# Attention in groups of four heads: queries' first half loaded a group and a half ahead, keys first, no maxima in the last group

**Profiler page.** One profiled execution on the slowest core, in us unless ns is written; L12 is line 12 of the kernel. 1 busy time (PEld: TensorE's weight loads), 2 busy tenths in 40 slices (PEclk: granted clock), 3 DMA queues, 4 the chain that ended last, 5 costly groups with the idle time before them and its releaser, 6 DMA issues. The chain is left out here.

```text
span 1369.4 us, 28380 instructions
## 1 busy us (share of the span) xinstructions
PE 1218.8 (89%) x8452; PEld 602.2 (44%) x8453; DVE 1037.2 (76%) x1564; ACT 751.7 (55%) x1568; POOL 538.1 (39%) x829
## 2 busy tenths in 40 slices
PE   5977848977899989989999899898989999997998
PEld 2543423322233333333333333333368787875665
DVE  6567768776698889888988898889845555554888
ACT  4534420665687778777877787778733333331000
POOL 6865734446523131313131313131047666673000
PEclk9998965787799999999999999999999999999999
DMA  6456414444431332233223321332167676663775
GB/s 211 152 161 209 160 58 140 167 141 156 125 84 64 93 102 63 71 94 102 66 71 91 102 74 65 90 103 71 56 186 229 213 215 207 208 198 119 224 231 176
DMA packets 120821, 183.10 MB, mean 134 GB/s; under 512 B 33629, under 2 KB 82173, under 8 KB 118718
## 3 DMA queue, kind: packets, MB, share of 16 engines
q1 hardware_dynamic: 105374, 139.89, 35.0%
q0 software_dynamic: 15360, 42.04, 9.1%
HBM read 101.04 MB, written 80.29 MB: 132 GB/s over the span
## 5 line engine op out<-in xcount | busy, mean ns | idle before, releaser
L998 DVE TENSOR_REDUCE mx<-pm 128x1 f32<-128x1024 f32 x536 | 652.9, 1224 | 109.3 <-PE pm L1048 108.9
L972 ACT ACTIVATE pr<-pst 128x512 f32<-128x512 f32 x1024 | 556.3, 596 | 217.6 <-PE pst L1065 174.5
L1048 PE MATMUL pm<-kt,qt 48*128 48x512 f32 x1072 | 423.4, 480 | 53.7 <-DMA qt<-s_q 38.0
L1065 PE MATMUL pst<-qt,kt 50*128 50x512 f32 x1024 | 398.3, 470 | 0.0
L1077 PE MATMUL po<-pr,vt 128*17 128x256 f32 x4096 | 339.7, 406 | 10.0 <-ACT osb L982 9.6
L1048 PEld LDWEIGHTS pm<-kt,qt 48*128 48x128 f32 x1072 | 171.7, 201 | 295.8 <-DVE mx L998 166.4
L890 POOL CAST mp<-mx 128x16 fp32r<-128x16 f32 x33 | 6.5, 197 | 429.0 <-DVE mx L998 429.0
L1228 POOL DMA_INDIRECT s_y<-ys_c,slot_c x144 | 140.0, 973 | 85.0 <-issue 46.9
L1077 PEld LDWEIGHTS po<-pr,vt 128*17 128x17 f32 x4096 | 69.8, 97 | 210.8 <-issue 139.1
L1065 PEld LDWEIGHTS pst<-qt,kt 50*128 50x128 f32 x1024 | 161.2, 196 | 1.2 <-ACT pr L972 1.2
L1305 PE MATMUL c_pG<-w13s,xt_c 128*128 x576 | 149.3, 382 | 0.1
(11 more groups left out here) (191 smaller groups left out, 1210.9 us busy)
## 6 DMA issues: line engine op xcount, KB each, us to landing
xg<-s_xg SPq DMA_DIRECT2D x144, 128.5 KB
yg<-s_y SPq DMA_DIRECT2D x32, 512.0 KB, 3.8
kt<-s_k SPq DMA_DIRECT2D x34, 256.0 KB
qt<-s_q SPq DMA_DIRECT2D x68, 128.0 KB
s_q<-stg SPq DMA_DIRECT2D x32, 256.0 KB
s_k<-stg SPq DMA_DIRECT2D x32, 256.0 KB
s_o<-osb SPq DMA_DIRECT2D x32, 256.0 KB, 2.0
vt<-s_v SPq DMA_DIRECT2D x17, 272.0 KB, 11.2
```

Of the source, the lines that this page charges most:

```text
L972: nc.scalar.activation(pr[:, (k % 2) * 4 + ORDER[i], :], pst[bank(gg, k, i)][:, :], ACT.Exp, scale=SCALE).then_inc(exp_ok, 1)
L998: nc.vector.tensor_reduce(mx[:, half, col:col + 1], pm[slot][:, :, :].rearrange("p a n -> p (a n)"), AX.X, ALU.max).then_inc(mx_free, 1)
L1048: mm = pe.matmul(pm[slot][:, kk, :], qt[buf][rows, half, pair, qi * P:(qi + 1) * P], kt[buf][rows, pair, kk * 512:(kk + 1) * 512], start=T ...
L1065: pe.matmul(pst[bank(buf, k, i)][:, :], kt[buf][rows, pair, kc * P:(kc + 1) * P], qt[buf][rows, half, pair, :], start=True, stop=True)\
```

**Old kernel.**

| what | value |
|---|---|
| median of 3 runs | 1374.53 us (1374.37 to 1380.82) |
| profiled execution | 1371.08 us, span 1369.4 us, mean granted clock 0.923 |
| PE busy | 1218.8 us (89%) |
| DVE busy | 1037.2 us (76%) |
| ACT busy | 751.7 us (55%) |
| POOL busy | 538.1 us (39%) |

**Task.**

```python
xn = layernorm(x)
q, k, v = heads(xn @ W_qkv + b_qkv)                 # (4, 16, 1024, 16) each
q, k = rope(q), rope(k)
attn = softmax(einsum('bhqd,bhkd->bhqk', q, k) * scale)
attn_out = einsum('bhqk,bhkd->bhqd', attn, v) @ W_out + b_out
out = x + attn_out + moe(xn)                        # top 4 of 16 experts, 2 shared
```

**Change tried.** Loads: in each group SyncE issues the keys of the next group first, then the second half of its queries, then the values. The first half of the queries is no longer among them: it is issued amid a group, once all score products of quads 0 to 7 are done, for the group after the next, into the half of the buffer that they have left, ahead of the store of the first half's output and of the row of maxima. Both still count on the semaphore `qk_in`. In the last group the maxima that belonged to group 0 anew (quads 4 to 15: 24 tasks, with their row) are not computed, and their loads, waits and splits are left out with them; to this end SyncE's and VectorE's loops have their last round written out.

```diff
--- before.py
+++ after.py
@@ -96,6 +96,14 @@
     emit(0)
     with eng.Fori(1, n) as j:
         emit(j)
+
+
+def rounds_last(eng, n, emit):
+
+    emit(0)
+    with eng.Fori(1, n - 1) as j:
+        emit(j)
+    emit(n - 1)
 
 
 def steps(eng, n, per, total, work):
@@ -225,7 +233,9 @@
                     for i in range(2):
                         sp.wait_ge(st_out[i], STORES * 16)
                         sp.wait_ge(v_out[i], TPB // 2 * 16)
-                    load_operands(sp, s_q, s_k, first["qt"], first["kt"][0], 0, first["qk_in"], first["late_in"])
+                    load_keys(sp, s_k, first["kt"][0], 0, first["qk_in"])
+                    load_queries(sp, s_q, first["qt"], 0, 0, first["qk_in"])
+                    load_queries(sp, s_q, first["qt"], 1, 0, first["late_in"])
                     load_values(sp, s_v, first["vt"], 0, 0, first["v_in"])
 
             def store_parts(k, t, b):
@@ -709,20 +719,28 @@
 K_RUNS = [(0, 2, 1), (0, 1, 1)]
 
 
-def load_operands(eng, s_q, s_k, qt, kt, gi, done, late):
-
-    for src, dst, runs, done in ((s_k, kt, K_RUNS, done), (s_q[0], qt[:, 0, :, :], Q_RUNS, done),
-                                 (s_q[1], qt[:, 1, :, :], Q_RUNS, late)):
-        for par in range(2):
-            row = par * LANE
-            for part, count, rep in runs:
-                heads = bass.ds(gi % 4 * HG + par * HG // 2, HG // 2)
-                parts = src[bass.ds(gi // 4, 1), part:part + count, :, heads, :].rearrange("b a d h t -> (b a) d (h t)")
-                if rep > 1:
-                    parts = parts.to_broadcast([rep, D, parts.shape[2]])
-                end = row + count * rep * D
-                eng.dma_start(dst[row:end].bitcast(F32), parts).then_inc(done, 16)
-                row = end
+def load_rows_of(eng, src, dst, runs, gi, done):
+
+    for par in range(2):
+        row = par * LANE
+        for part, count, rep in runs:
+            heads = bass.ds(gi % 4 * HG + par * HG // 2, HG // 2)
+            parts = src[bass.ds(gi // 4, 1), part:part + count, :, heads, :].rearrange("b a d h t -> (b a) d (h t)")
+            if rep > 1:
+                parts = parts.to_broadcast([rep, D, parts.shape[2]])
+            end = row + count * rep * D
+            eng.dma_start(dst[row:end].bitcast(F32), parts).then_inc(done, 16)
+            row = end
+
+
+def load_keys(eng, s_k, kt, gi, done):
+
+    load_rows_of(eng, s_k, kt, K_RUNS, gi, done)
+
+
+def load_queries(eng, s_q, qt, half, gi, done):
+
+    load_rows_of(eng, s_q[half], qt[:, half, :, :], Q_RUNS, gi, done)
 
 
 def load_values(eng, s_v, vt, j, gg, done):
@@ -783,9 +801,14 @@
 
 
 
-        def uses(k):
+        def final(g):
+            return isinstance(g, int) and g == NG - 1
+
+        def uses(k, g=0):
             tasks = [(AHEAD + 2 * k + i) % 32 for i in range(2)]
             more = {ROWS1: ["rows"], ROWS0: ["rows"]}.get(k, [])
+            if final(g) and k >= SWITCH:
+                return more if k == ROWS1 else []
             return tasks + more
         FIRST = AHEAD + 1
         FIRST_ROWS = 18
@@ -798,10 +821,6 @@
 
         @block.sync
         def _(sp):
-            def load(buf, gi):
-
-                load_operands(sp, s_q, s_k, qt[buf], kt[buf], gi, qk_in[buf], late_in[buf])
-
             def load_v(buf, j, gg):
                 load_values(sp, s_v, vt[buf], j, gg, v_in[buf])
 
@@ -819,7 +838,9 @@
                 dst = s_o[bass.ds((j % 2) * 2 * HG + gg * HG, HG), :, bass.ds((j // 2) * T + half * QH, QH)]
                 sp.dma_start(dst.rearrange("h w t -> (h w) t"), osb[:, half, :]).then_inc(o_out[half], 16)
 
-            load(1, 1)
+            load_keys(sp, s_k, kt[1], 1, qk_in[1])
+            load_queries(sp, s_q, qt[1], 0, 1, qk_in[1])
+            load_queries(sp, s_q, qt[1], 1, 1, late_in[1])
             load_v(1, 0, 1)
             store_half(sp, s_q, s_k, first["stg"], B - 1, 0, first["st_out"][0])
             rows(FIRST_ROWS, 0, 0)
@@ -835,18 +856,24 @@
                     g = j * 2 + gg
                     if not (isinstance(g, int) and g == 0):
                         sp.wait_ge(st_ok, g * 64)
-                        load(1 - gg, (g + 1) % NG)
-                        sp.wait_ge(pv_ok, 2 * g * QUADS)
-                        load_v(1 - gg, (j + gg) % (NG // 2), 1 - gg)
+                        if not final(g):
+                            load_keys(sp, s_k, kt[1 - gg], g + 1, qk_in[1 - gg])
+                            load_queries(sp, s_q, qt[1 - gg], 1, g + 1, late_in[1 - gg])
+                            sp.wait_ge(pv_ok, 2 * g * QUADS)
+                            load_v(1 - gg, j + gg, 1 - gg)
                     if gg == 1:
                         store(2 * g - 1, 1, j, 0)
                     elif not (isinstance(j, int) and j == 0):
                         store(2 * g - 1, 1, j - 1, 1)
-                    rows(place(g, ROWS1, 2), 1, gg)
-                    if isinstance(g, int):
+                    rows(place(g, ROWS1, len(uses(ROWS1, g)) - 1), 1, gg)
+                    if isinstance(g, int) and g < 2:
                         weights(g)
+                    if not (isinstance(g, int) and g >= NG - 2):
+                        sp.wait_ge(st_ok, g * 64 + 32)
+                        load_queries(sp, s_q, qt[gg], 0, g + 2, qk_in[gg])
                     store(2 * g, 0, j, gg)
-                    rows(place(g, ROWS0, 2), 0, 1 - gg)
+                    if not final(g):
+                        rows(place(g, ROWS0, 2), 0, 1 - gg)
 
             def weights(g):
 
@@ -865,13 +892,12 @@
                 sp.dma_start(keep["b_out"][:], b_out.rearrange("(a c) -> a c", a=1).to_broadcast([P, C]))\
                     .then_inc(w_in, 16)
 
-            rounds(sp, NG // 2, body)
+            rounds_last(sp, NG // 2, body)
             for i in range(2):
                 sp.wait_ge(plan_out[i], 64 * NT // 2)
             for k in range(FIRST_XG):
                 load_slots(sp, s_xg, keep, k, k)
             store(2 * NG - 1, 1, NG // 2 - 1, 1)
-            sp.wait_ge(mrow_in[0], 32 * (NG + 1))
             sp.wait_ge(eid_in, 32)
 
         @block.gpsimd
@@ -940,7 +966,8 @@
                             tiles = []
                         for tile in tiles[:2]:
                             fetch(*tile)
-                        split(2 * g + 2 - half, half, place(g, SWITCH - 1 if half else SWITCH + 7, 1))
+                        if half or not final(g):
+                            split(2 * g + 2 - half, half, place(g, SWITCH - 1 if half else SWITCH + 7, 1))
                         if isinstance(j, int) and j == 0 and i < 2:
                             if i == 0:
                                 wait_alone(pool, keep_ok, 2, passed)
@@ -1018,11 +1045,11 @@
                 for gg in range(2):
                     g = j * 2 + gg
                     for k in range(QUADS):
-                        if k in (SWITCH, SWITCH + 8):
+                        if k == SWITCH or k == SWITCH + 8 and not final(g):
                             need(dve, mp_ok, 2 * g + 1 + k // 8)
-                        if isinstance(j, int) and gg == 0 and k == 3:
+                        if isinstance(j, int) and j == 0 and gg == 0 and k == 3:
                             plan_tiles(nc, planned, plan, sums_ok, eid_ok, pads_ok, inside_ok)
-                        for i, what in enumerate(uses(k)):
+                        for i, what in enumerate(uses(k, g)):
                             use = place(g, k, i)
                             slot = (FIRST + before[k] + i) % 2
                             if what == "rows":
@@ -1030,7 +1057,7 @@
                                 maxrows(use, slot, half, g if half else g + 1)
                             else:
                                 maximum(use, slot, what)
-            rounds(dve, NG // 2, body)
+            rounds_last(dve, NG // 2, body)
 
         @block.tensor
         def _(pe):
@@ -1098,17 +1125,18 @@
                     g = j * 2 + gg
                     for k in range(QUADS):
                         q = g * QUADS + k
-                        if k == SWITCH:
+                        if k == SWITCH and not final(g):
                             pe.wait_ge(qk_in[1 - gg], LOAD * (j + 1 + gg))
-                        if k == SWITCH + 8:
+                        if k == SWITCH + 8 and not final(g):
                             pe.wait_ge(late_in[1 - gg], LATE * (j + 1 + gg))
                         mbuf = gg if k < SWITCH else 1 - gg
-                        us = uses(k)
+                        us = uses(k, g)
                         slots = [(FIRST + before[k] + i) % 2 for i in range(len(us))]
 
                         for m in range(2):
                             for kk in range(2):
-                                max_half(mbuf, us[m], slots[m], place(g, k, m), kk)
+                                if len(us) > 1:
+                                    max_half(mbuf, us[m], slots[m], place(g, k, m), kk)
```

(5 more changed lines are left out.)

**Effect.** New time over old: 0.958, so faster.

| what | before | changed |
|---|---|---|
| median | 1374.45 us (1374.34 to 1380.82) | 1316.71 us (1314.02 to 1318.17) |
| ratio of the times | 1 | 0.958 (95% interval 0.955 to 0.961) |
| profiled execution | 1371.08 us, span 1369.4 us | 1316.27 us, span 1313.5 us |
| mean granted clock | 0.923 | 0.947 |
| PE / DVE / ACT / POOL busy | 1218.8 / 1037.2 / 751.7 / 538.1 us | 1190.5 / 1006.7 / 751.9 / 537.8 us |

The change takes 57.7 us off, 4.2%. The time lies in the predicted range, 11.7 us above the 1305 us forecast.

What follows compares the result with a forecast made beforehand. TensorE was taken to set the attention's pace, VectorE and ScalarE close behind. Fifteen waits at 4.7 us give about 70 us, the last group's maxima under 1 us more: 1305 us, between 1296 and 1334.

Steps and rivals of the forecast that it cites:

- The wait goes: At quad 4 of each group: keys, two thirds of the bytes, land after about 8.3 us, 1.9 us early; no wait.
- Each wait costs more than itself: Behind each quad 4 wait the granted clock stands at 0.51 for about 7 us, losing some 2.8 us.
- what one wait costs: Per quad 4 wait: 2.5 us waiting plus 2.8 us slow clock, 5.3 us; counted at 4.7 us.
- The 2.8: Loss in 7 slow us: ScalarE takes 6 exponentials instead of 11.7, less 0.6 us for the turned row.
- The cross-check on a group of 44.8 us: One whole group: 64 exponentials at 0.6 us are 38.4, rows and output copies about 1.3, plus one wait's 5.3 us.
- fifteen waits, all worth the same: Quad 4 waits, the second group's included: 15 at 4.7 us each, about 70 us gained.
- The last group loses 24 maxima ... under 1 us: Last group: 24 maxima go, but exponentials still need 2.4 us a quad, so the gain is under 1 us.
- The feared fall of the clock: Last group: more idle TensorE time could lower the clock there, at a few us.
- The way to slower: Mid-group queries delay the next group's row of maxima, keys still late: two waits a group, about 1400 us; slower: 0.03.

**Why the direction and the mechanism were right, and the size too large.**

**The main cause of the gain.** In every group but the first TensorE had stood still for about 2.5 us at quad 4, until the next group's queries landed, and afterwards ran part of the group at half clock. Loading the queries' first half half a group earlier ended both. The twelve groups from the fourth to the fifteenth fell from 546.8 to 498.0 us (45.6 to 41.5 each), their granted clock rose from 0.95 to 1.00, and this is 48.8 of the span's 55.9 us. With this early load alone, and the last group left as it was, the kernel took 1318.6 us, ratio 0.958, as with the whole change.

**"The wait goes": right.** The forecast was that the keys alone would land in time, since they are two thirds of the bytes. No wait for keys or queries is left in the trace. The proportion by bytes is not a law, though: with the queries' second half issued ahead of the keys, 0.38 MB, the keys landed 12.7 us after their own issue, the wait was back at 4 to 5 us in most groups, and the kernel took 1410 us. The change needs the keys at the head of the group.

**"Each wait costs more than itself": right, and shown.** Eight spare products in place of the wait, in the kernel before, kept the clock at 1.00 in seven of eleven groups and took 1.6% off (ratio 0.984, 0.978 to 0.990), though the transfers ran as before. Without them the granted clock was 0.99 in the wait that ended at 412.3 us and 0.51 in the 7 us behind it. The Trainium skill, in "TensorE: Matmul & The Clock Gate", section HAM oscillation — how this bites in real kernels, describes a kernel in which a DMA wait between bursts of products brings the low clock back each time; the trace agrees, at 0.51.

**The step that was mis-sized: what one wait costs.** The prediction put it at 2.5 + 2.8 = 5.3 us and used 4.7. It measured 45.6 - 41.5 = 4.1 us, of which 2.5 is the wait and 1.6 the slow clock. The 2.8 was worked out from the last group's slow stretch of 7 us. Of the twelve groups five had a long one (mean clock 0.93): they took 46.3 us with a wait of 2.6, so the slow clock cost 46.3 - 41.5 - 2.6 = 2.2 us. Seven had a short one (0.96): 45.0 us with a wait of 2.4, so 1.1 us. Behind the wait that ended at 551.1 us, for example, the clock was back at 1.00 by 556. So 4.7 us was right for a wait with a long slow stretch and was put on all of them. The cross-check on a group of 44.8 us seemed to bear 5.3 out only because two errors cancelled: that group's wait was a short 1.9 us with a short slow stretch, and the check put a group at full clock at 39.7 us, from 0.6 us for an exponential and 1.3 us for rows and copies; it is 41.5, since half a quad takes 1.22 us and a row of maxima about 1 us. Over twelve groups this is 12 x 0.6 = 7 us of the shortfall.

**The step that failed: fifteen waits, all worth the same.** The waits of the second and third group were counted in full, 2 x 4.7 = 9.4 us, and the two groups gave 1.7. There GpSimd sets the pace: the rows of maxima that it prepares and TensorE turns came near 310, 340 and 368 us before and after the change. The wait for queries went and the waits for GpSimd in the second group grew from 7.9 and 5.0 to 10.4 and 6.1 us. This is 8 us more of the shortfall. The forecast was 70 us against 55.9 between the traces; the two steps together make up that difference to within 1 us. This share varies by execution: in another one of the changed kernel the two groups took 115.8 us, more than the 112.5 of the kernel before, as TensorE then waited 4.2 us for the third row too and the third group ran at a clock of 0.86, not 0.92. That GpSimd sets the stretch is read from these times, and from GpSimd's own waits, which up to the third row are all for its own transfers; the run that filled TensorE's waits for it with spare products (1317.8 us, beside 1316.6 for the changed kernel on the same chip) fits it but was no clean test, as its filling ran at the low clock itself.

**"The last group loses 24 maxima ... under 1 us": near, for another reason.** Putting the maxima back left the span from the fifteenth group to the end at 459.9 us, as without them, though the attention itself ended 1.6 us later (84.7 against 83.1 us from the fifteenth group on). The prediction named the exponentials as what would hold the pace. But without the maxima TensorE was still busy 9.69 of 10 us there (915 to 925 us), ScalarE 8.99: the products for maxima run beside score products in the other half of the array's rows, so half a quad takes 1.22 us with and without them. The feared fall of the clock did not come; it stayed at 1.00.

**The way to slower,** that the mid-group queries would make the next group's row of maxima late, did not occur: the row's transfer is issued 13.6 us after those loads (639.36 against 625.73 us), and no wait for it is in the trace.

**What to carry to other kernels.**

A short wait of TensorE that recurs has two prices, the wait and the slow clock behind it; take the second from all its occurrences, not from one, as here it ran from some 3 us to 20. Before counting a wait, look whether another engine's chain ends the same stretch at the same time in any case: there its removal only lengthens the next wait. When a product is taken away, check first whether it shared the array with one that stays.

**What the runs showed of the hardware.**

- Eight spare products that nothing reads made a kernel 1.6% faster, as the granted clock then stayed at 1.00 behind them.
- Being busy did not by itself keep the clock. 34 spare products in a row, of 48 rows by 512 columns each and with no product beside them, ran from 299.6 us on; TensorE counts as busy for all 8.70 us from 303.0 to 311.7, and the granted clock there was 0.50.
- Left-over waits of 0.7 to 0.9 us behind eight such products were followed by a fall of the clock in all four groups that had them; left-over waits of 0.3 to 0.5 us, in five others, by none.
- A slow stretch can be long. With the last group's maxima left out and the loads as before, one wait of 2.8 us was followed by half clock for 19 us, in which TensorE was busy all the time; in the last 10 of them no transfer ran.
- Exchanging two groups of four transfers in one queue moved the kernel from 1317 to 1410 us, by more than the whole change.
